# Layer-0 weight sums beside the QKV projections, and LayerNorm, ternary weights and FFN in one interleaved stage

**Profiler page.** How to read it: one execution, slowest core, us unless ns; L and a number is a source line. 1 busy time by engine, 2 the same in 40 slices (tenths; PEclk the granted TensorE clock), 3 DMA queues, 4 the chain that set the end, 5 groups by cost and what they waited for, 6 DMA issues and landing times. The chain is left out here.

```text
span 4323.5 us, 50433 instructions; the slowest of 8 cores (4172.4 to 4323.5 us)
## 1 busy us (share of the span) xinstructions
PE 3334.6 (77%) x19186; PEld 1632.2 (38%) x19348; DVE 1051.8 (24%) x1521; ACT 1346.6 (31%) x1461; POOL 255.3 (6%) x295
## 2 busy tenths in 40 slices
PE   3988884148999658766757599778999999699971
PEld 2433332134444323111117245344654655344450
DVE  3235553592000161111133011111210111021013
ACT  2156761343222024999913111111110111112010
POOL 0000000000000001000000211100000101000013
PEclk9999997558999759999975799889999999799985
DMA  6064008772011553930051589997443879954396
GB/s 136 1 184 147 1 11 291 263 248 63 30 39 39 97 89 85 240 106 1 1 185 66 130 130 160 167 164 122 76 74 58 132 116 147 172 82 77 59 161 237
DMA packets 320752, 495.84 MB, mean 115 GB/s; under 512 B 26656, under 2 KB 232736, under 8 KB 316320
## 3 DMA queue, kind: packets, MB, share of 16 engines
q0 software_dynamic: 216624, 234.93, 35.9%
q1 hardware_dynamic: 103792, 256.45, 17.9%
HBM read 590.71 MB, written 118.75 MB: 164 GB/s over the span
## 5 line engine op out<-in xcount | busy, mean ns | idle before, releaser
L1201 PE MATMUL ps<-ex_xT,m_ring 128*128 128x384 bf16 (+2 forms) x6112 | 1058.0, 336 | 94.8 <-issue 59.3
L1201 PEld LDWEIGHTS ps<-ex_xT,m_ring 128*128 128x128 bf16 x6144 | 609.5, 99 | 543.6 <-issue 130.4
L351 ACT ACTIVATE at_p<-ps 128x1536 bf16<-128x1536 f32 (+3 forms) x542 | 724.6, 1494 | 128.4 <-PE ps L313 125.6
L1244 PE MATMUL ps<-m_ring,ex_h 128*128 128x512 bf16 x2314 | 526.6, 388 | 56.2 <-DMA m_ring<-L_ffn_w_down 43.0
L1317 DVE TENSOR_TENSOR ex_h<-ps,ex_h 128x384 bf16<-128x384 f32 (+2 forms) x384 | 218.2, 569 | 1000.7 <-ACT ex_h L1286 1000.7
L1286 ACT ACTIVATE ex_h<-ps 128x384 bf16<-128x384 f32 (+2 forms) x384 | 191.3, 499 | 812.0 <-PE ps L1201 811.9
L1244 PEld LDWEIGHTS ps<-m_ring,ex_h 128*128 128x128 bf16 x2368 | 235.4, 100 | 344.6 <-issue 80.7
L331 PE MATMUL ps<-at_p,onesb 128*32 128x512 bf16 (+4 forms) x1664 | 299.3, 384 | 0.0
L313 PE MATMUL ps<-b_zq,b_zk 32*128 32x512 bf16 x1024 | 139.5, 396 | 120.5 <-ACT at_p L351 119.1
L610 PE MATMUL ps<-f_xln,f_w1t 128*128 128x512 bf16 x1003 | 221.7, 380 | 6.5 <-DMA f_b<-L_ffn_b 5.5
L622 PE MATMUL ps<-f_w2t,f_h 128*128 128x512 bf16 x1003 | 225.4, 379 | 1.1
(11 more groups left out here) (198 smaller groups left out, 2537.0 us busy)
## 6 DMA issues: line engine op xcount, KB each, us to landing
m_ring<-L_ffn_w_gate POOLq DMA_DIRECT2D x64, 1024.0 KB, 25.1
m_ring<-L_ffn_w_up POOLq DMA_DIRECT2D x64, 1024.0 KB, 31.3
m_ring<-L_ffn_w_down POOLq DMA_DIRECT2D x64, 1024.0 KB, 26.9
xg<-at_zrow SPq DMA_DIRECT2D x16, 2048.0 KB, 23.7
th_w<-L_ffn_W SPq DMA_DIRECT2D x32, 1024.0 KB, 9.8
te_w<-L_ffn_W SPq DMA_DIRECT2D x64, 512.0 KB, 4.6
ye<-at_zrow SPq DMA_DIRECT2D x16, 2048.0 KB, 43.6
ln_x<-x SPq DMA_DIRECT2D x48, 512.0 KB, 5.3
```

The costliest lines, as they stand in the source:

```text
L351: s.activation(p[:, (n % nr) * 1536:(n % nr) * 1536 + width[n]], k.psum[:, (n % 2) * 1536:(n % 2) * 1536 + width[n]], AF.Exp, scale=scale) ...
L1201: m = pe.matmul(k.bank(2 * (i % 3) + half, w), weight_slot(ring, s)[:, dc * 512 + f % 4 * 128:dc * 512 + f % 4 * 128 + 128], xT[:, dc * CA ...
L1244: m = pe.matmul(k.bank(3 * dh + t % 3), h[:, fc * CAP + t * 128:fc * CAP + t * 128 + 128], weight_slot(ring, s0 + fc // 8)[:, (fc % 8) * 5 ...
```

**Starting point.**

- measured time, three runs: 4341.4 us median (4331.56 to 4602.16)
- the profiled execution: 4324.97 us, span of its slowest core 4323.5 us
- spans of the eight cores: 4172.4 to 4323.5 us
- mean granted TensorE clock by core: 0.877 to 0.881
- busy: TensorE, ScalarE, VectorE: 77%, 31%, 24%
- QKV projections: about 84 to 252 us of the span
- sums, LayerNorm, ternary weights: about 707 to 1000 us
- feed-forward products of layer 0: about 1003 to 1460 us

**Computes.**

```python
x = x + L0_attn(layernorm(x))            # causal, 16 heads of 64, D = 1024, T = 2048
# L0_ffn, FF = 4096
def _ternary(w):
    scale = max(mean(abs(w)), 1e-8)
    w_t = clip(round(w / scale), -1, 1)
    return w + stop_gradient(w_t - w)
h = gelu(layernorm(x) @ _ternary(W1).T + b1)     # W1 is 4096 x 1024
x = x + h @ _ternary(W2).T + b2                  # W2 is 1024 x 4096
x = x + L1_attn(layernorm(x))            # low rank 32
x = x + L1_moe(layernorm(x))             # 8 experts, top 2
```

**Patch.** The sums of |W1| and |W2| are taken in the QKV block: the SyncE queue loads 64 pieces of 128x1024 into six buffers, and after two of every three evictions each of VectorE and ScalarE sums one piece. The four stages of the feed-forward part become one block. All its engines follow one list: four token tiles, the 64 weight tiles, and the other token tiles before each chunk. `turn` is a transpose of a tile, `up` a group of the first product, `down` a group of the second; while the weights are made, the first chunk's `up` groups and three `down` groups are put between the transposes. `down` goes by halves of the features. The banks for `up` are two instead of four, those for transposes two instead of four; both steps of a ternary tile write one buffer. The removed bodies of the old stages are cut from the diff.

```diff
-def qkv_projections(k, xln, wq, wk, wv, q, kk, v):
+def qkv_projections(k, xln, wq, wk, wv, q, kk, v, w1, w2):
 
     nc = k.nc
-    mm, eva, evv = k.sems("qkv_mm", "qkv_read_act", "qkv_read_dve")
+    *ld, mm, eva, evv, suma, sumv = k.sems(*[f"qkv_w{i}" for i in range(6)], "qkv_mm", "qkv_read_act", "qkv_read_dve",
+                                           "qkv_sum_act", "qkv_sum_dve")
     n_fm = 2 * DC * 4
-    with nc.Block() as block:
+    n_all = n_fm + 2 * KC
+    views = [w1.rearrange("(p a) d -> p (a d)", p=128), w2.rearrange("(p a) d -> p (a d)", p=128)]
+    part = {m: m - m // 3 for m in range(n_all // 2) if m % 3 < 2}
+    with k.sbuf("qkv_w", [128, 6 * 1024], F32) as w, k.sbuf("qkv_abs", [128, 1024], BF16) as ab, nc.Block() as block:
+        @block.sync
+        def _(s):
+            for i in range(64):
+                if i >= 6:
+                    s.wait_ge((sumv, suma)[i % 2], i // 2 - 2)
+                s.dma_start(out=w[:, i % 6 * 1024:i % 6 * 1024 + 1024],
+                            in_=views[i // 32][:, i % 32 * 1024:i % 32 * 1024 + 1024]).then_inc(ld[i % 6], 16)
+
         @block.tensor
         def _(pe):
             pe.wait_ge(k.cast_landed, 16 * k.casts)
-            for n in range(n_fm + 2 * KC):
+            for n in range(n_all):
                 if n >= 4 and n % 2 == 1:
                     pe.wait_ge(eva, n // 2 - 1)
                 elif n >= 4:
@@ -234,15 +247,29 @@
 
         @block.scalar
         def _(s):
-            for n in range(1, n_fm + 2 * KC, 2):
+            for m in range(n_all // 2):
+                n = 2 * m + 1
                 s.wait_ge(mm, n + 1)
                 s.activation(target(n), k.bank(n % 4), AF.Copy).then_inc(eva, 1)
+                if m in part:
+                    i = 2 * part[m] + 1
+                    s.wait_ge(ld[i % 6], 16 * (i // 6 + 1))
+                    if part[m] >= 1:
+                        s.wait_ge(suma, part[m])
+                    s.activation(ab[:, :], w[:, i % 6 * 1024:i % 6 * 1024 + 1024], AF.Abs,
+                                 accum_out=k.absum[:, i:i + 1]).then_inc(suma, 1)
 
         @block.vector
         def _(vec):
-            for n in range(0, n_fm + 2 * KC, 2):
+            for m in range(n_all // 2):
+                n = 2 * m
                 vec.wait_ge(mm, n + 1)
                 vec.tensor_copy(target(n), k.bank(n % 4)).then_inc(evv, 1)
+                if m in part:
+                    i = 2 * part[m]
+                    vec.wait_ge(ld[i % 6], 16 * (i // 6 + 1))
+                    vec.reduce_sum(k.absum[:, i:i + 1], w[:, i % 6 * 1024:i % 6 * 1024 + 1024], axis=AX.X,
+                                   apply_absolute_value=True).then_inc(sumv, 1)
 
 
...
-def l0_attention(k, x_in, x_out, W, xg):
+def l0_attention(k, x_in, x_out, W, xg, w1, w2):
...
-def l0_ffn(k, x_in, x_out, W):
-    ternary_thresholds(k, W["W1"], W["W2"])
-    with contextlib.ExitStack() as es:
-        xln = es.enter_context(k.sbuf("f_xln", [128, DC * T], BF16))
-        layernorm(k, x_in, xln)
-        w1t = es.enter_context(k.sbuf("f_w1t", [128, DC * FF], BF16))
-        w2t = es.enter_context(k.sbuf("f_w2t", [128, FC * D], BF16))
-        ternary_weights(k, W["W1"], W["W2"], w1t, w2t)
-        ffn(k, xln, w1t, w2t, x_in, x_out, W)
+def l0_ffn(k, x_in, x_out, W):
...
+    items = [("x", 0, t) for t in range(4)] + [("w", i, 0) for i in range(64)] + [("x", c, t) for c in (1, 2, 3) for t in range(4)]
+    x_item = {it[1:]: i for i, it in enumerate(items) if it[0] == "x"}
+    with contextlib.ExitStack() as es:
+        sb = lambda name, shape, dt: es.enter_context(k.sbuf(name, shape, dt))
+        w1t, w2t = sb("f_w1t", [128, DC * FF], BF16), sb("f_w2t", [128, FC * D], BF16)
+        h, xln = sb("f_h", [128, FC * 512], BF16), sb("f_xln", [128, 2 * DC * 512], BF16)
+        win, tile = sb("f_in", [128, 4 * 1024], F32), sb("f_tile", [128, 2 * 1024], BF16)
+        res = sb("f_res", [128, 2 * 512], F32)
+        b1, b2 = sb("f_b1", [128, FC], F32), sb("f_b2", [1, D], BF16)
+        stt, mv, rstd = sb("f_stt", [128, 4 * 12], F32), sb("f_mv", [128, 8], F32), sb("f_rstd", [128, 4], F32)
+        tot, row = sb("f_tot", [128, 2], F32), sb("f_row", [1, 4], F32)
+        block = es.enter_context(nc.Block())
+        w1v, w2v = w1t.rearrange("p (c n) -> p c n", c=DC), w2t.rearrange("p (c n) -> p c n", c=FC)
+        xv = xln.rearrange("p (b c t) -> p b c t", b=2, c=DC)
+        var = mv.rearrange("p (t s) -> p t s", s=2)[:, :, 1]
+
+        def source(i):
+            kind, a, t = items[i]
+            if kind == "x":
+                return x_in[a * 512 + t * 128:a * 512 + t * 128 + 128, :]
+            if a < 32:
+                return W["W1"][a * 128:(a + 1) * 128, :]
+            r, c = divmod(a - 32, 4)
+            return W["W2"][r * 128:(r + 1) * 128, c * 1024:(c + 1) * 1024]
+
+        def place(i):
+            kind, a, t = items[i]
+            if kind == "x":
+                return xv[:, a % 2, :, t * 128:t * 128 + 128]
+            if a < 32:
+                return w1v[:, :, a * 128:(a + 1) * 128]
+            r, c = divmod(a - 32, 4)
+            return w2v[:, c * 8:c * 8 + 8, r * 128:(r + 1) * 128]
+
+        def staged(i):
+            return win[:, i % 4 * 1024:i % 4 * 1024 + 1024]
+
+        def made(i):
+            return tile[:, i % 2 * 1024:i % 2 * 1024 + 1024]
+
+        def result(n):
+            return res[:, n % 2 * 512:n % 2 * 512 + 512]
+
+        def rows(n):
+            c, r = divmod(n, 8)
+            hf, t = divmod(r, 4)
+            return slice(c * 512 + t * 128, c * 512 + t * 128 + 128), slice(hf * 512, hf * 512 + 512)
+
+        def order(turn, up, down):
+
+            for i in range(4):
+                turn(i)
+            fc, n = 0, 0
+            for j in range(64):
+                turn(4 + j)
+                while fc < FC and fc <= j - 1 and 5 * fc <= 3 * j:
+                    up(0, fc)
+                    fc += 1
+                if fc == FC and j % 3 == 2 and n < 3:
+                    down(n)
+                    n += 1
+            for n in range(n, 7):
+                down(n)
+            turn(x_item[1, 0])
+            turn(x_item[1, 1])
+            down(7)
+            turn(x_item[1, 2])
+            turn(x_item[1, 3])
+            for c in range(1, 4):
+                for fc in range(FC):
+                    up(c, fc)
+                    if c < 3 and fc in (FC // 2, FC - 1):
+                        for t in ((0, 1), (2, 3))[fc == FC - 1]:
+                            turn(x_item[c + 1, t])
+                for n in range(8 * c, 8 * c + 8):
+                    down(n)
+
...
+            def load(i):
+                if i >= 4:
+                    q.wait_ge(til, i - 3)
+                q.dma_start(out=staged(i), in_=source(i)).then_inc(ind[i % 4], 16)
+
+            def residual(n):
+                if n >= 2:
+                    q.wait_ge(sto[n % 2], 16 * (n // 2))
+                q.dma_start(out=result(n), in_=x_in[rows(n)]).then_inc(rsl[n % 2], 16)
+
+            for i in range(4):
+                load(i)
             with nc.allow_non_contiguous_dma("bias by feature"):
                 q.dma_start(out=b1[:, :], in_=W["b1"].rearrange("(c p) -> p c", p=128)).then_inc(lb, 16)
+            for i in range(4, 8):
+                load(i)
+            residual(0)
+            residual(1)
+            for i in range(8, 68):
+                load(i)
+
+            def store(n):
+                q.wait_ge(ad, n + 1)
+                q.dma_start(out=x_out[rows(n)], in_=result(n)).then_inc(sto[n % 2], 16)
+                if n + 2 < 32:
+                    residual(n + 2)
+
+            for n in range(4):
+                store(n)
+            for c in range(4):
+                if c < 3:
+                    for t in range(4):
+                        load(x_item[c + 1, t])
+                for n in range(max(4, 8 * c), 8 * c + 8):
+                    store(n)
+            for st in sto:
+                q.wait_ge(st, 16 * 16)
+
+        @block.vector
+        def _(v):
+            def statistics(c):
+                v.wait_ge(til, x_item[c, 0])
+                for t in range(4):
+                    i = x_item[c, t]
+                    v.wait_ge(ind[i % 4], 16 * (i // 4 + 1))
+                    v.bn_stats(stt[:, t * 12:t * 12 + 6], staged(i)[:, 0:512])
+                    v.bn_stats(stt[:, t * 12 + 6:t * 12 + 12], staged(i)[:, 512:1024]).then_inc(sts, 1)
+                for t in range(4):
+                    v.wait_ge(sts, 4 * c + t + 1)
+                    v.bn_aggr(mv[:, 2 * t:2 * t + 2], stt[:, t * 12:t * 12 + 12]).then_inc(agg, 1)
+                v.wait_ge(sqr, c + 1)
+                v.reciprocal(rstd[:, :], var).then_inc(rsd, 1)
+                v.wait_ge(rsd, c + 1)
+
+            def normalise(c, t):
+                i = x_item[c, t]
+                if i >= 2:
+                    v.wait_ge(tr, i - 1)
```

(196 more changed lines are left out.)

**Outcome.** Run time went down by 4.6%.

The changed kernel took 4143.86 us, the median of 4 runs (4139.52 to 4240.86), beside 4345.82 us for the kernel before (4 runs). The ratio is 0.9543, with a 95% interval of 0.951 to 0.9575: some 198 us less.

The account below looks back on a forecast made before the run. Bound by serial stages where the change acts; 15 + 160 + 378 + 15 + 5 us give 573 against 758, 185 us less, minus 5 for the sums, 180: 4341 becomes about 4160 us, range 4125 to 4205.

Parts of the forecast that it names:

- the charge: QKV block: sums moved beside the projections fit in engine gaps; 5 us charged for first load and some late evictions.
- 15 us up to the weight tiles: Start of the new feed-forward stage: about 15 us for loads and statistics of four token tiles.
- 160 us for them: 64 weight tiles: VectorE 131 us, TensorE 143 us, coupled by two tile buffers, so taken as 160 us.
- 398 us behind them: After the weight tiles: 378 us of remaining products, 15 us for twelve token tiles' transposes and waits, 5 us tail.
- TensorE near its limit in the weight part: Weight part: TensorE needs 65 us transposes, 56 us up, 22 us down products, 143 us, beside VectorE's 131 us.
- what a down group brings there: Weight part: three down groups, 22 us of TensorE at full clock, counted within its 143 us there.
- The prediction's slow way out: Mixed part and half the long products behind it stay at granted clock 0.50: about 4410 us; slower given 0.01.
- The other rival: Mixed part: ScalarE loads a 1.28 us table at 64 copy/Gelu turns, needing some 190 us; 4190 us, no separate chance.

**Why the prediction was right, and where its terms were not.**

**The main cause.** 4160 us were predicted and 4144 measured. The change took 189 us off the stretch between the out-projection of layer 0 and layer 1 (763.9 to 575.0 us, medians of eight cores), and that is nearly all of the 198 us that the ratio of 0.9543 stands for. It is two separate gains. With the sums alone moved beside the QKV projections the kernel took 4231.6 us, and the stretch lost 101.7 us. With the fused stage alone it took 4244.9 us, and the stretch lost 88.3 us. Of these, 59 us are the first chunk's products placed between the weight tiles: with the order unmixed and all else as changed, layer 1 started 58.8 us later and the kernel took 4198.8 us. The other 29 us are what the fused stage has besides, and most of them stand ahead of the weight tiles. From its first load to the first comparison of a weight tile it takes 18.3 us, for the statistics and transposes of four token tiles, where the LayerNorm stage of all sixteen took 40 us. With the order unmixed, the way from the out-projection's end to the first comparison was 24.1 us, and 56.0 with the sums moved alone. How this splits between the deferred token tiles and the stage boundaries that are gone was not tried.

**The sums are hidden.** The prediction argued from an idle DMA (1 GB/s) and engines busy for 37 and 34 of 174 us, and charged 5 us. VectorE and ScalarE rose to 70 and 65 us, the DMA to 194 GB/s, and the block took 169.4 instead of 169.3 us, so the charge was 5 us too high. TensorE stayed busy for 170 of 174 us: no sum held up a copy that it was waiting for. Engines busy a fifth of a stage, beside a DMA that stands idle for all of it, were room for such work.

**The sum.** It took 15 us up to the weight tiles, 160 us for them, and 398 us behind them: 573 us against 758. Measured are 18, 151 and 400 us (first load to first comparison, from there to the last, and from there to layer 1), 569 us against 758. So the total was right to 4 us, and that is in part luck, as terms missed in both directions: the 160 us were TensorE's 143 with an allowance for the coupling, and the 151 us are VectorE's 131 with its stalls. With the 5 us for the sums, 180 us were forecast and 189 show.

**First term that failed: TensorE near its limit in the weight part.** The prediction gave TensorE 65 us of transposes, 56 of up and 22 of down products, 143 us, beside VectorE's 131 us, and called both near their limit. The 65 us were read from a stage at a granted clock of 0.50, where eight transposes take 1.01 us; products between them raised the clock, and eight took 0.61 us. TensorE's three kinds of work took 40.9, 61.8 and 22.7 us, 125 in all. The groups of the changed kernel between 726 and 877 us, core 3 (busy us, mean ns of one, idle before and its causes):

```profile
L634 DVE SCALAR_TENSOR_TENSOR f_tile<-f_in,thr,f_tile 128x1024 bf16<-128x1024 f32 x64 | 82.2, 1285 | 7.0 <-DVE f_tile L632 0.5
L694 PE MATMUL ps<-f_xln,f_w1t 128*128 128x512 bf16 x256 | 61.8, 385 | 0.0
L632 DVE TENSOR_SCALAR f_tile<-f_in,thr 128x1024 bf16<-128x1024 f32 x64 | 47.9, 748 | 16.6 <-PE ps L681 13.7 <-DMA f_in<-L_ffn_W 2.9
L681 PE MATMUL ps<-identb,f_tile 128*128 128x128 bf16 x521 | 40.9, 224 | 36.2 <-DVE f_tile L634 24.3 <-ACT f_w1t L733 7.9 <-ACT f_w2t L733 4.0
```

TensorE was idle for 36 us, most of it waiting for a compared tile; VectorE waited 17 us. With the first comparison of every tile made twice, 48 us of extra VectorE work, the part grew by 46.1 us. VectorE set the pace, and TensorE did only behind the three down groups.

**Second term that failed: what a down group brings there.** A down group is 33 matmuls of the second product, put whole between two transposes. The prediction counted three of them, 22 us, as work hidden behind VectorE. Here is one, from the timeline of the same core (start, duration, engine, line, operation; the bracket is idle time before it and what ended it):

```profile
840.61 1.28 DVE L634 SCALAR_TENSOR_TENSOR f_tile<-f_in,thr,f_tile 128x1024 bf16<-128x1024 f32 x1
840.66 7.07 PE L708 MATMUL ps<-f_w2t,f_h 128*128 128x512 bf16 x32
...
841.81 0.75 DVE L632 TENSOR_SCALAR f_tile<-f_in,thr 128x1024 bf16<-128x1024 f32 x1
842.66 1.28 DVE L634 SCALAR_TENSOR_TENSOR f_tile<-f_in,thr,f_tile 128x1024 bf16<-128x1024 f32 x1
...
847.98 1.07 PE L681 MATMUL ps<-identb,f_tile 128*128 128x128 bf16 x16
...
848.71 0.75 DVE L632 TENSOR_SCALAR f_tile<-f_in,thr 128x1024 bf16<-128x1024 f32 x1 [4.76 <-PE ps L681]
```

The group holds TensorE for 7.3 us. VectorE has two tile buffers, fills both, and stands 4.8 us until the next transposes have read one. With the three groups taken out of the weight part and put right behind it, the part shrank by 19.4 us and layer 1 came only 2.0 us later. An up group, 1.9 us long, causes no such stall: with all 32 still in the part and no down group, VectorE's first comparisons waited at most 2.0 us for transposes in all, on any core. There the overlap is real, and nearly all that the mixing gives is theirs: with no product in the part layer 1 came 56.8 us later than with the up groups alone in it.

**The rivals.** The prediction's slow way out was a granted clock of 0.50 in the mixed part and beyond. It was 0.98 and 0.99 (rows of the section on the result). The page TensorE: Matmul & The Clock Gate of the Trainium skill says in its Part 4 that the full clock doesn't engage for the transpose mode. In the unmixed order the weight part, transposes only, stood at 0.50, which agrees; but TensorE was busy there for only 64 of 133 us, and no run tells the kind of work from the amount. The other rival was a table load at each turn of ScalarE between copy and Gelu, 64 of them. The prediction's price for it, 190 us of ScalarE in the mixed part, was too high: 67 us of copies, 32 Gelus of 0.69 us and 64 loads of 1.28 us make 171. The stage has eight, four at the square roots and four at the return to Gelu:

```profile
L725 ACT ACT_TABLE_LOAD x4 | 5.1, 1283 | 114.3 <-DVE f_mv L617 114.3
L739 ACT ACT_TABLE_LOAD x4 | 5.1, 1283 | 4.2 <-PE ps L694 4.1
```

This is as the page ScalarE: Activation LUTs of the Trainium skill has it in its section on table sets: cheap functions such as copy lie in every set, and each set has one expensive function. The trace agrees: of the eight loads of the stage none stands at one of the 64 turns.

**What the stage still pays.** Of the 402 us behind the weight part TensorE works 388. Half of the rest is the 7.3 us in front of the up groups, 6.7 of them at two places. There ScalarE stands 2.2 and 2.4 us at the square root of the next chunk's statistics, whose tiles land late, and loads a table before it and another behind it, 1.28 us each. TensorE has only two banks for up groups, and waits for the Gelu behind all this.

**What isn't explained.** The ratio stands for 198 us and the traces show 189 us before layer 1. The interval of the ratio, some 14 us to either side, holds that difference. Single cores don't repeat well in layer 1: core 3 took 2812 us there in the trace before and 2859 in the trace after, with the same counts of expert matmuls, and was the slowest after, but not before. Half of that stands in one group, whose waits for the experts' up weights grew from 25 to 49 us; what makes them so was not tried.

**To carry to other kernels.**

Look for stages in which one engine alone is busy, and for the stage elsewhere in which the DMA and that engine idle: moving the work there gave 102 us for nothing that could be measured. When two engines are interleaved in one order, keep each piece given to the one shorter than what the buffers between them let the other run ahead: pieces of 1.9 us were hidden, pieces of 7.3 us against two tiles of 2.05 us were paid for. And cost TensorE's work at the clock that the new neighbourhood will grant, not at that of the idle stage it is read from.

**What the chip showed that was not expected.**

- Eight transposes of 128x128 took 1.01 us at a granted clock of 0.50, and 0.61 us between products at 0.98.
- In the first LayerNorm stage, 0 to 84 us, the record shows a clock of 1.00 for a TensorE busy 14 us, yet its eight transposes took 1.01 us as at 0.50. The granted clock of a stretch before any heavy work is better checked against a duration.
